# Eight slots of probabilities instead of six, the late weights in freed input, and a new order string

### What is the reference?

```python
def attn(x, wq, wk, wv, wo):                 # x: (1, 4096, 256)
    q, k, v = x @ wq.T, x @ wk.T, x @ wv.T   # 16 heads, d_k = 16
    scores = jnp.einsum('bhqd,bhkd->bhqk', qh, kh) / jnp.sqrt(d_k)
    scores = jnp.where(causal, scores, -10000.0)
    a = jax.nn.softmax(scores, axis=-1)
    return jnp.einsum('bhqk,bhkd->bhqd', a, vh).transpose(0, 2, 1, 3).reshape(B, S, D) @ wo.T

def ffn(x, W_r, W_k, W_v, mu_r, mu_k):
    x_prev = jnp.concatenate([zeros, x[:, :-1, :]], axis=1)
    xr = mu_r * x + (1.0 - mu_r) * x_prev
    xk = mu_k * x + (1.0 - mu_k) * x_prev
    r = jax.nn.sigmoid(xr @ W_r.T)
    return r * (jnp.square(jax.nn.relu(xk @ W_k.T)) @ W_v.T)

x = x + attn(layernorm(x), wq, wk, wv, wo)
x = x + ffn(layernorm(x), W_r, W_k, W_v, mu_r, mu_k)
```

### What was edited?

`probs` gets eight slots instead of six, 4,032 bytes of each partition for a slot. The buffer `late` (8,192 bytes of each partition), which held the four late weights, is no longer a buffer of its own: it becomes the part of `shared` in which the turned input of chunks 3 and 4 lay. So the loads of the late weights now wait until the values of chunks 0 to 4 are made and their projections done. The string ORDER is another merge of the same eight streams: the number of each letter is unchanged.

```diff
 FREED_CHUNKS = 3
+LATE_CHUNKS = 2
...
-PSLOTS = 6
+PSLOTS = 8
...
 ORDER = (
-    "llllkkllkllklkqlkkllvkkkkqkklvqkklqkkqkkqkkkvkkqkkvkqkkqkvqqqqvvlvqkkkvlkkkkvmmlklmmkmmkkvkmmvmlklvm",
-    "mkmmmkmmvmvkkmmmkkkkvmkkmmmvmmmmkvmmmkkkkvmmmmmmkmmvmmskmskvsmsmmmvsmmvsmmmvppkmmmspmkmspmsmppsmkmvm",
-    "kmmklmsmsmmkpsmmkmsmkmpsmsmppmsmmpsmmmspkmkssmmmppfpmmfvpmsmsmfmvfmmvmsmmsvmpmfmmfpfmmmmsvfsmmsvmmss",
...
-    "ppsmmsfmsmmsmpmmssmmpmmssmmpmmspmfsmmmmsfpmmsmsmpmsmmssmmsmpmmssmpmpsmmsmpmsmmsmpmsmmsmpmsmmsmpfmfmf",
-    "spmsfspsmfssppspsfspspsspfsspsfspsspssffpppffffffffffff",
+    "llllkkllkllklkqlkkllvkkkkqkklvqkklqkkqkkqkkkvkkqkkvkqkkqkvqqqqvvlvqkkkkkkvlkvmmkmmlkmlmkkkkmmmkvvvkm",
+    "mkmvmmmkmmmmkvlvmvklkkmkmmmkvmkmmmmvmmkkkkkmmmmvmmvmmmmmkkvmmmmsvvmsskmvsmskmmppmskkkkmmspmpmsvmsmsm",
+    "ppmvvmmmmsmsmpvpmfmkmssmmsvmfmssmksmmpmmkmmkppkpmmsmmsmppmssmmpmmspvmssmmmpmmspmmvvkmmmkmsskmfsmmkvk",
...
+    "smmpsmmpffmssmmmmpmsmmspmmsfsmmmmfppmmmsmsmmpfmssmmpsmsmmpmfffpmpmsmssmmpmmmssmpmmmsfmmmsfmsmsmmpmsm",
+    "msfmsmpspssffspfsspppsspspssfpsspsspsspspppffffffffffff",
 )
...
-        late = sb("late", [P, 4 * NC * D])
+        late = shared[:, FREED_CHUNKS * NC * T:(FREED_CHUNKS + LATE_CHUNKS) * NC * T]
+        assert 4 * NC * D <= LATE_CHUNKS * NC * T and (NT - FREED_CHUNKS - LATE_CHUNKS) * NC * T >= (QT + 1) * D
...
                 elif kind == "late_load":
+
+                    sp.wait_ge(v_ready, (FREED_CHUNKS + LATE_CHUNKS) * TB)
+                    sp.wait_ge(lo_ready, max(number["project", j, 1] for j in range(FREED_CHUNKS + LATE_CHUNKS)) + 1)
                     for name in late_w:
                         sp.dma_start(late_w[name], a[name].rearrange("(c p) o -> p c o", p=P)).then_inc(late_loaded, 16)
```

More of the change, by code:

```diff
@@ L192 @@
 ORDER = (
-    "llllkkllkllklkqlkkllvkkkkqkklvqkklqkkqkkqkkkvkkqkkvkqkkqkvqqqqvvlvqkkkvlkkkkvmmlklmmkmmkkvkmmvmlklvm",
-    "mkmmmkmmvmvkkmmmkkkkvmkkmmmvmmmmkvmmmkkkkvmmmmmmkmmvmmskmskvsmsmmmvsmmvsmmmvppkmmmspmkmspmsmppsmkmvm",
-    "kmmklmsmsmmkpsmmkmsmkmpsmsmppmsmmpsmmmspkmkssmmmppfpmmfvpmsmsmfmvfmmvmsmmsvmpmfmmfpfmmmmsvfsmmsvmmss",
[L196 to L199, removed]
-    "ppsmmsfmsmmsmpmmssmmpmmssmmpmmspmfsmmmmsfpmmsmsmpmsmmssmmsmpmmssmpmpsmmsmpmsmmsmpmsmmsmpmsmmsmpfmfmf",
-    "spmsfspsmfssppspsfspspsspfsspsfspsspssffpppffffffffffff",
+    "llllkkllkllklkqlkkllvkkkkqkklvqkklqkkqkkqkkkvkkqkkvkqkkqkvqqqqvvlvqkkkkkkvlkvmmkmmlkmlmkkkkmmmkvvvkm",
+    "mkmvmmmkmmmmkvlvmvklkkmkmmmkvmkmmmmvmmkkkkkmmmmvmmvmmmmmkkvmmmmsvvmsskmvsmskmmppmskkkkmmspmpmsvmsmsm",
+    "ppmvvmmmmsmsmpvpmfmkmssmmsvmfmssmksmmpmmkmmkppkpmmsmmsmppmssmmpmmspvmssmmmpmmspmmvvkmmmkmsskmfsmmkvk",
+    "ppmffsmmvmsmsmfpfvmmsvmfssmmpmfmffpmmmmfmssmmpmsmmpslmmfmsmmsfmpffmspmfmsmmpmmsfsfmmsmsmfvmmmsmmfpmm",
+    "vspmmpsmpmssmmpmsmmpmmssmpmmsvmsmmvmmpmffpmsmsmmmpmmmpmmsvmsmsmmfmmmsfmmsmsmpmsmfmfsmpmmfmmmsmmsmpmp",
+    "mssmpmfmsmmpmmssmpfmmsmmsmpmmsmpmmmsfppmmfmmsvmfssmmpsmsmmmpmmsmpsmsmmpsmmsmpmsmmsppmsmmsmpmmsmmsmpm",
+    "fmmfpfmmmmsmsfmmsmsmmmpmsmmmssmpmmssmpmpmmssmpmmsfmssmmmpmmssmpmsmmfmmmsfmmsmpmsmsmpmssmmpmsmfmsmpsm",
+    "smmpsmmpffmssmmmmpmsmmspmmsfsmmmmfppmmmsmsmmpfmssmmpsmsmmpmfffpmpmsmssmmpmmmssmpmmmsfmmmsfmsmsmmpmsm",
+    "msfmsmpspssffspfsspppsspspssfpsspsspsspspppffffffffffff",
 )
```

### What did one profiled run look like?

One profiled execution on the slowest core, in us unless ns is written; L12 is line 12 of the kernel. 1 busy time (PEld: TensorE's weight loads), 2 busy tenths in 40 slices (PEclk: granted clock), 3 DMA queues, 4 the chain that ended last, 5 costly groups with the idle time before them and its releaser, 6 DMA issues.

```text
span 340.0 us, 15506 instructions; the slowest of 8 cores (335.3 to 340.0 us)
## 1 busy us (share of the span) xinstructions
PE 313.1 (92%) x6776; PEld 214.4 (63%) x6776; DVE 249.4 (73%) x538; ACT 216.1 (64%) x317; POOL 72.9 (21%) x213
## 2 busy tenths in 40 slices
PE   8768979999899999999999999999999999999895
PEld 8435636556674666756775666577676666677673
DVE  3786368976792888887979798897998998860022
ACT  1334414357583566775878777889587788899932
POOL 5389245522221020101110103010100101010020
PEclk9999979999997999999999999999999999999999
DMA  6989799871220500000000021000000000000000
GB/s 171 272 224 167 126 174 155 119 106 13 69 53 2 144 4 2 18 4 3 19 4 4 7 64 51 4 5 4 17 4 4 19 5 4 4 5 3 18 4 15
DMA packets 10274, 17.76 MB, mean 52 GB/s; under 512 B 2410, under 2 KB 5434, under 8 KB 10186
## 3 DMA queue, kind: packets, MB, share of 16 engines
q1 hardware_dynamic: 9040, 14.23, 19.2%
q0 software_dynamic: 1024, 2.47, 4.4%
q10 hardware_dynamic: 144, 0.07, 0.1%
HBM read 9.02 MB, written 0.53 MB: 28 GB/s over the span
## 4 chain that ended last, share of the span: by engine, by line
PE 64%; DVE 12%; issue 7%; DMA 7%; ACT 5%; POOL 2%; SPq 2%; POOLq 0%; ACTq 0%; DVEq 0%
PE ctx_ps L1134 17%; PE banks L1059 15%; DVE row_max L873 9%; PE banks L1100 8%; PE banks L1041 8%; PE banks L1022 7%; DMA values<-core_x 4%; PE banks L1181 4%; ACT probs L730 4%; DMA queries<-ctx_sb 2%; DVE bn L787 1%; PE banks L1200 1%; PE banks L1008 1%; PE banks L972 1%; DVE shared L929 1%
## 5 line engine op out<-in xcount | busy, mean ns | idle before, releaser
L873 DVE TENSOR_REDUCE row_max<-banks 128x1 f32<-128x512 f32 x288 | 180.7, 683 | 23.9 <-PE banks L1059 17.9
L730 ACT ACTIVATE probs<-banks,pow_out 128x1008 f32<-128x1008 f32 (+3 forms) x164 | 163.6, 1035 | 37.5 <-PE banks L1100 34.7
L1059 PE MATMUL banks<-keys,queries 59*64 59x512 f16 (+3 forms) x704 | 87.0, 361 | 5.4 <-DMA queries<-ctx_sb 1.8
L1134 PE MATMUL ctx_ps<-probs,values 128*32 128x126 f32 (+1 forms) x2656 | 83.8, 264 | 1.2 <-issue 0.8
L1100 PE MATMUL banks<-queries,keys 59*64 59x126 f16 (+1 forms) x2656 | 72.2, 215 | 5.2 <-ACT probs L730 2.7
L1134 PEld LDWEIGHTS ctx_ps<-probs,values 128*32 128x32 f32 x2656 | 63.6, 109 | 17.1 <-issue 14.4
L1100 PEld LDWEIGHTS banks<-queries,keys 59*64 59x64 f16 x2656 | 54.4, 106 | 19.8 <-issue 14.5
L1059 PEld LDWEIGHTS banks<-keys,queries 59*64 59x64 f16 x704 | 28.8, 104 | 35.2 <-DVE row_max L873 16.9
L665 POOL TENSOR_SCALAR_AFFINE_SELECT probs<-probs 62x126 f32<-62x126 f32 x64 | 18.8, 294 | 144.1 <-ACT probs L730 144.1
L1041 PE MATMUL banks<-wvT,shared 128*128 128x256 f32 x128 | 34.7, 396 | 1.0 <-DVE row_max L873 0.8
L1022 PE MATMUL banks<-shared,wkT 128*128 128x512 f32 x64 | 33.3, 656 | 0.3 <-ACT shared L689 0.3
(11 more groups left out here) (122 smaller groups left out, 231.3 us busy)
## 6 DMA issues: line engine op xcount, KB each, us to landing
values<-core_x SPq DMA_DIRECT2D x8, 512.0 KB, 12.9
keys<-halves SPq DMA_DIRECT2D x32, 128.0 KB, 5.7
keys<-halves POOLq DMA_DIRECT2D x16, 128.0 KB, 5.1
keys<-core_key_rows SPq DMA_DIRECT2D x16, 88.0 KB
queries<-max_turned SPq DMA_DIRECT2D x64, 0.5 KB
shared<-core_xqp SPq DMA_DIRECT2D x1, 640.0 KB, 9.3
queries<-ctx_sb SPq DMA_DIRECT2D x4, 144.0 KB, 4.9
shared<-core_xq SPq DMA_DIRECT2D x4, 126.0 KB
```

The source lines that it names most:

```text
L730: nc.scalar.activation(probs[:, s % PSLOTS, :, 0:w], scores[:, 2 * (s % 2):2 * (s % 2) + 2, 0:w], ACT.Exp, scale=pow_out[:, 5:6]).then_inc ...
L873: nc.vector.reduce_max(row_max[:, slot, e, n, c:c + 1], bank, AXX).then_inc(max_done, 1)
L1059: last = nc.tensor.matmul(bank[head_rows(x, 64), at:at + w], queries_of(g, x, e, slice(RS * r, RS * (r + 1))), keys_of(g, x, e, T * c, w), ...
L1134: last = nc.tensor.matmul(ctx_ps[32 * i:32 * i + 32, first:TQ], values[:, v0:v0 + 32], probs[:, slots[x], e, at:at + TQ - first], start=(k ...
```

### How long did it take before?

| | before |
|---|---|
| time, median of 3 runs (us) | 340.6 (340.05 to 341.65) |
| time of the profiled execution (us) | 341.8 |
| its span, slowest core (us) | 340.0 |
| spans of the other cores (us) | 335.3 to 338.5 |
| mean granted TensorE clock, by core | 0.989 to 0.999 |
| TensorE matmul busy | 313.1 us (92%) |
| VectorE, ScalarE, GpSimd busy | 249.4, 216.1, 72.9 us |

### Faster or slower?

The edit cost 1.0% of the run time.

The kernel takes 344.93 us, the median of 17 runs (341.73 to 347.85), where the kernel before took 340.6 us in as many runs. The ratio of the runs to those of before is 1.0101, with a 95% interval of 1.0076 to 1.0127: it is slower by about 1%. The execution that was profiled took 343.1 us, and its cores' spans are 337.0 to 341.3 us (before: 335.3 to 340.0). In the two sittings in which the first six experiments ran, the granted clock stood at 0.81 of the full one from about 18 to 177 us on most cores (a mean of 0.91 over the span, in the kernel before too), so those times lie some 15 us higher, only times of one sitting are compared, and ratios, and clocks and spans over all runs, leave out the slow runs, in which one die lagged or the time was over 1.5% above the fastest.

What follows compares the result with a forecast made beforehand. TensorE was taken to bound the kernel, with 14.4 us of idle time winnable; two or three us won, some given back, net 1.2: 340.6 - 1.2 = 339.4 us, between 335.5 and 343.0.

Steps and rivals of the forecast that it cites:

- TensorE bounds the kernel where the change acts.: Whole kernel: TensorE's matmuls are busy for 313.1 of 340.0 us, so only its idle time can be won.
- 14.4 us are left between 40 and 320 us: TensorE's idle time outside the first 40 and last 20 us, 5% of that stretch; only these can be won.
- a net 1.2 us: Between 40 and 320 us: a better mix may take two or three us, misjudged short waits give some back.
- The slots and the late weights: Two more slots remove no wait; the late weights' move takes no time from TensorE, their wait over when reached.
- The new string is the whole effect: Slots only allow another order of the same 6776 matmuls; any gain comes from the order.
- no exponential waited for a slot before: Kernel before: no exponential's wait for the value matmuls that free a slot is listed among the long ones.
- the slots allow another order: Two more slots remove no wait but permit a better mix of maxima and scores, exponentials made further ahead.
- The way to the other side: From 240 to 280 us, bunched row maxima make TensorE wait some 3 us more; about 343 us, slower 0.24.

Runs made afterwards that it cites:

- the first six experiments: Hole filled, old last 108 steps, new last 108 steps alone, buffers alone, mixing behind the maxima, mixing among them: ratios 1.0128, 1.0021, 1.0381, 1.0188, 1.0149, 1.0024.

### Why was the prediction wrong?

The forecast was 339.4 us, 1.2 us faster; measured were 344.93 us, and the ratio to before is 1.0101 (1.0076 to 1.0127). The main cause is the new order of the last 108 of the 855 steps. (Both orders have done the same set of steps after 747, so times at that step can be compared and the two can be joined there.) With these last steps back in the old order, and the buffers and the first 747 steps new, the kernel is level with before (355.76 against 355.48 us in one sitting, ratio 1.0021, interval 0.9985 to 1.0058). With the new ones, save for two value products moved forward among them, it took 359.4 us in the same sitting. In the kernel as changed TensorE takes 2.1 us longer from step 747 to its last matmul (55.0 against 52.9 us, low clock counted at half; 56.1 against 52.9 as it stands).

**"TensorE bounds the kernel where the change acts."** This is the step that failed. It holds by the sum (313 of 340 us), but not in the last 60 us. There the path runs through VectorE's row maxima of the last unit (range 3, group 3; 30 of 0.683 us, which overlap a little: 18.9 us busy), the way of these maxima into the queries, and then ScalarE's 16 exponentials of that unit. VectorE's instructions on core 3, before and then after; columns are start, duration, engine, line and tiles:

```profile
278.07 1.29 DVE L873 TENSOR_REDUCE row_max<-banks 128x1 f32<-128x512 f32 x2 [0.82 <-PE banks L1059]
279.28 0.40 DVE L913 TENSOR_SCALAR shared<-shared,mv,ve 126x256 f32<-126x256 f32 x1
279.77 8.20 DVE L873 TENSOR_REDUCE row_max<-banks 128x1 f32<-128x512 f32 x13
288.16 5.01 DVE L873 TENSOR_REDUCE row_max<-banks 128x1 f32<-128x512 f32 x8 [0.19 <-PE banks L1059]
293.59 4.41 DVE L873 TENSOR_REDUCE row_max<-banks 128x1 f32<-128x512 f32 x7 [0.42 <-PE banks L1059]
```

```profile
276.43 2.48 DVE L878 TENSOR_REDUCE row_max<-banks 128x1 f32<-128x512 f32 x4 [0.63 <-PE banks L1064]
278.83 0.44 DVE L918 TENSOR_SCALAR shared<-shared,mv,ve 126x256 f32<-126x256 f32 x1
279.19 4.39 DVE L878 TENSOR_REDUCE row_max<-banks 128x1 f32<-128x512 f32 x7
283.62 0.61 DVE L934 SCALAR_TENSOR_TENSOR shared<-banks,mu,shared 128x126 f32<-128x126 f32 x2
284.46 0.60 DVE L934 SCALAR_TENSOR_TENSOR shared<-banks,mu,shared 128x126 f32<-128x126 f32 x2 [0.24 <-ACT shared L766]
284.98 1.88 DVE L878 TENSOR_REDUCE row_max<-banks 128x1 f32<-128x512 f32 x3
287.46 5.76 DVE L878 TENSOR_REDUCE row_max<-banks 128x1 f32<-128x512 f32 x9 [0.60 <-PE banks L1064]
293.68 1.89 DVE L878 TENSOR_REDUCE row_max<-banks 128x1 f32<-128x512 f32 x3 [0.45 <-PE banks L1064]
295.99 2.49 DVE L878 TENSOR_REDUCE row_max<-banks 128x1 f32<-128x512 f32 x4 [0.43 <-PE banks L1064]
```

Before, the maxima run almost back to back, with 0.6 us of waits for their matmuls. After, four operations that mix the tokens of range 2 lie among them, 1.4 us from the first's start to the last's end with the gap between, and those waits are 1.5 us. From the first maximum to the last it takes 22.5 us instead of 20.8, and the first score of the last unit comes 28.5 us after the first matmul of its maxima, not 27.3 (medians of 8 cores). ScalarE on core 3 from then on, before and then after:

```profile
305.19 3.22 ACT L730 ACTIVATE probs<-banks,pow_out 128x1008 f32<-128x1008 f32 x3 [0.28 <-PE banks L1100]
308.31 0.26 ACT L740 COPY ctx_sb<-ctx_ps 128x126 f32<-128x126 f32 x1
308.45 3.30 ACT L730 ACTIVATE probs<-banks,pow_out 128x1008 f32<-128x1008 f32 x3
312.00 4.08 ACT L730 ACTIVATE probs<-banks,pow_out 128x1008 f32<-128x1008 f32 x4 [0.25 <-PE banks L1100]
316.27 5.51 ACT L730 ACTIVATE probs<-banks,pow_out 128x1008 f32<-128x1008 f32 x6 [0.20 <-PE banks L1100]
```

```profile
304.94 2.09 ACT L735 ACTIVATE probs<-banks,pow_out 128x1008 f32<-128x1008 f32 x2 [1.11 <-PE banks L1105]
306.93 0.26 ACT L750 COPY early<-banks 128x126 f32<-128x126 f32 x1
307.27 2.09 ACT L735 ACTIVATE probs<-banks,pow_out 128x1008 f32<-128x1008 f32 x2
309.25 0.26 ACT L745 COPY ctx_sb<-ctx_ps 128x126 f32<-128x126 f32 x1
309.55 2.09 ACT L735 ACTIVATE probs<-banks,pow_out 128x1008 f32<-128x1008 f32 x2
312.15 1.10 ACT L735 ACTIVATE probs<-banks,pow_out 128x1008 f32<-128x1008 f32 x1 [0.51 <-PE banks L1105]
313.50 8.84 ACT L735 ACTIVATE probs<-banks,pow_out 128x1008 f32<-128x1008 f32 x9 [0.25 <-PE banks L1105]
```

The 16 exponentials take from 305.19 to 321.78 us before, 16.6 us, and from 304.94 to 322.34 us after, 17.4 us: a copy that used to come after them now lies inside, and the two waits for scores among them grew from 0.45 to 0.76 us. The 1.2 us of the way to the first score and the 0.8 us of the exponentials are most of the 2.1 us. TensorE's 93% doesn't show any of this. That it isn't TensorE's idle time that counts was tried by filling it: with these two value products moved into a hole of 1.4 us that TensorE has before the last unit's first score, hole and low clock behind it were gone and the kernel still stood at 1.0128 (1.0091 to 1.0164) of before. And each half of the new tail was run alone, behind the new first 747 steps. From step 747 to TensorE's last matmul it takes 53.2 us with the old tail, 54.0 us with the new steps only up to the last unit's first score, 54.6 us with them only from there on, and 55.1 to 55.2 us with all of them where the clock didn't fall. The times of the two halves, ratios 1.005 (1.0018 to 1.0083) and 1.004 (1.0007 to 1.0073), agree, but lie too near the old tail's 1.0021 to show it by themselves. The Trainium skill, page "Perfetto Trace Analysis", section "Identifying Performance Opportunities", warns that the matmul busy share is not a good measure of how near TensorE is to its limit, and that the most contended engine can change along a kernel. The traces agree with the second: of the 20 us from 280 us on, in the kernel before, TensorE's matmuls were busy for 18.68 (93%) and VectorE for 17.61, and it is VectorE's chain there that the end hangs on.

**"14.4 us are left between 40 and 320 us", of which a net 1.2 us was to be won.** The sum counted TensorE's idle time and gave the clock no term. A gain there was: TensorE came to step 747 at 278.0 instead of 278.8 us, low clock counted at half (279.4 instead of 280.3 as it stands). But over the runs the granted clock fell more often. The mean clock of the cores was 0.9902 with the change and 0.9949 before; 0.0047 of 340 us is 1.6 us, of the 2.4 us by which the median core's span grew (338.9 against 336.5 us; clock and span of before are from a later sitting). The 0.8 us that remain are less than the 1.3 us by which the profiled executions differ (2.1 lost, 0.8 gained), so the split is rough. Two places are new. One is behind the hole of 1.4 us before the last unit's first score, where TensorE waits for that unit's maxima: on 5 of 8 cores it ran at 1.2 instead of 2.4 GHz for 3.4 us there, and on these the way from that score to TensorE's last matmul took 30.1 to 30.7 us, against 29.1 to 29.2 us on the other three. On core 6, the row with the hole and one behind it:

```profile
306.00:308.00 2.00, 0.56 (x36) 0.45 (x32) 0.00 (x0) 0.79 (x1) 0.53 (x2) 1.00 0.15 42
...
310.00:312.00 2.00, 2.00 (x49) 1.24 (x45) 0.00 (x0) 1.02 (x3) 0.00 (x0) 0.50 0.00 0
```

The other is at about 182 us, seen on core 3; before and then after, TensorE's matmul time first among the busy columns and the clock third from the end:

```profile
160.00:170.00 10.00, 9.69 (x307) 7.02 (x309) 8.86 (x22) 8.63 (x14) 1.74 (x6) 1.00 0.01 4
170.00:180.00 10.00, 9.59 (x267) 6.49 (x256) 8.11 (x16) 7.58 (x12) 0.68 (x5) 1.00 0.01 3
180.00:184.00 4.00, 4.00 (x114) 2.48 (x116) 3.92 (x8) 3.35 (x4) 0.30 (x1) 1.00 0.02 4
```

```profile
160.00:170.00 10.00, 8.52 (x219) 6.03 (x217) 7.87 (x15) 6.75 (x10) 0.59 (x2) 1.00 0.01 3
170.00:180.00 10.00, 9.17 (x215) 6.38 (x215) 8.72 (x20) 6.92 (x13) 0.84 (x4) 1.00 0.02 3
180.00:184.00 4.00, 4.00 (x62) 2.08 (x65) 2.22 (x5) 1.70 (x4) 0.58 (x2) 0.57 0.00 0
```

TensorE's matmuls were busy for 17.7 instead of 19.3 us of the 20 before it, with no single long hole. Of 56 profiled cores of kernels that share the new first 747 steps, 25 had a low stretch at this step (near 198 us where the clock stood at 0.81 before); of 24 that share the old ones with six slots none had, nor of 8 with eight slots, so it comes with the order. This takes part of the gain of the first 747 steps. It doesn't take all of it on the median core: in the four profiled kernels with the new first steps that ran at the full clock, it reached step 747 at 278.9 to 280.0 us, low clock included, against 280.3 us in the one profile of the kernel before. Why the kernel with the old last steps is then level and not faster stays open. Why TensorE is less busy there wasn't tried. The Trainium skill, page "TensorE: Matmul & The Clock Gate", section "HAM oscillation — how this bites in real kernels", describes a wait for a DMA after which TensorE goes on at half clock. The place behind the late maxima is such a case on five of eight cores, with 1.4 us of wait and 3.4 us of low clock. So is, on all eight, the wait of 3.9 to 4.6 us for the late weights in the kernel with the new buffers and the old order. The place at 182 us is not.

**The slots and the late weights.** "The new string is the whole effect" fits the kernel as changed: it lists no wait of TensorE for a late weight. That no exponential waited for a slot before was right, and so was that the slots allow another order: with six slots and the new last 108 steps the exponentials waited 10.8 us for value products to free a slot, and the ratio was 1.0381 (1.033 to 1.0433). But the two buffers are not harmless by themselves. With them and the old order the kernel was 1.9% slower (361.57 against 355.48 us, interval 1.0143 to 1.0232), since TensorE waited 4.0 us for late weights whose loads had to wait for the values of chunk 4, with the clock at half for 3.4 or 6.8 us there on every core.

**The way to the other side** was named as bunched maxima from 240 to 280 us that make TensorE wait some 3 us, with 343 us. The engine was right, and the time was nearer than the forecast, 1.9 us too low. The place and the form were not right: TensorE's busy time rose in that stretch (38.25 instead of 37.65 us), the weight loads' waits for row maxima fell over the whole span (15.2 instead of 16.9 us), and what grew was the length of the last unit's chain of maxima, not the number that stand together.

**What stays open.** How the 2.1 us of the last steps divide among single steps. Putting the mixing alone among the maxima of the old order gave a ratio of 1.0024 (1.0006 to 1.0042), at most part of it. Taking it out of the new order made the kernel no faster either time: once a PSUM bank that the mixing still held came free late (ratio 1.0149). Once the way to the first score did shorten, to 27.4 to 27.5 us on the four cores where the clock stayed, but the way from there to TensorE's last matmul grew to 29.9 to 30.7 us (1.0105). Nor was the changed kernel run in the sittings of the experiments; its ratio stems from its own.

### What carries over to other kernels?

Near the end of a kernel with a last unit of fixed dependent work, ask what that unit's chain is (here maxima, their transfer, exponentials), on every engine that it uses, and what each other step costs inside it; the busy share of the busiest engine doesn't show it. Moving a step out of one link can lengthen the next, so time each link and the sum. Read an order change by times at steps up to which both orders have done the same set, and join the two orders there: the joined orders located what the whole-span sums hid, and their baseline is the kernel that shares the other part, not the one before. Give the clock a term of its own: behind the hole of 1.4 us the low clock made the rest of the way 1.0 to 1.5 us longer on the cores that it struck. And a load into freed memory waits for the step that frees it, so such a move needs an order that frees it early: without one it cost 1.9% here.

### What was not expected of the hardware?

One hole of 1.4 to 1.5 us in TensorE's work, on all eight cores alike, was followed by 3.4 us at half clock on five cores and not on three. Behind a wait of 3.9 to 4.6 us for the late weights it came on eight of eight. At the step near 182 us a fall came on 25 of 56 profiled cores, with no hole over 0.4 us in the 5 us ahead of it. What set the struck cores apart from the others wasn't found, and the slowest core is what is timed. The slowest core's span grew more than the median core's: 342.7 against 338.8 us for the slowest (median of the runs), 338.9 against 336.5 us for the median core, the runs of before again from a later sitting.
